# Ten buffers for result rows, early loads, no bank wait in four sums, and six shared halves behind the pages of a fused RNN and mixture-of-experts kernel

## The edit

- `yl` becomes a ring of 10: five more buffers lie in `x1`, which is free once the tiles are routed and their shared parts are done.
- The loads of tiles 5 to 9 come right behind the last page's loads in the queue; those of tiles 10 to 15 in pairs just ahead of the stores of tiles 3, 4 and 5. The store of tile 3 is put behind the last scatter.
- `last_sum` of tiles 6 to 9 no longer waits for a normalisation of tiles 0 to 6; from tile 10 on the wait stays.
- AFTER is 6: the last three shared halves that stood between pages move behind the last page, six in all.
- The output buffers `yn` are four instead of three.
- The inverse root of tile 5 is computed on GpSimd, as for the later tiles, and not by Newton steps on VectorE.

```diff
     PAD_AT, PAGES_FROM = 277, 250
     SWITCH = 280
     LOOK = 4
-    NX, NW, NH, NY, NT, NE, NL, NG, NS, NP, NB = 10, 7, 3, 5, 5, 8, 5, 3, 3, 3, 4
-    APART, FILL, AFTER, BETWEEN = 0, 0, 3, 3
+    NX, NW, NH, NY, NT, NE, NL, NG, NS, NP, NB = 10, 7, 3, 5, 5, 8, 10, 3, 3, 3, 4
+    NYL, NYN = 5, 4
+    APART, FILL, AFTER, BETWEEN = 0, 0, 6, 3
...
     SOON, GAP = 6, 4
+    END_OF_ALL = 10 ** 6
     STORED = [SLOT[UNIT_OF_PAGE[j - 1]]["send"] for j in (EARLY_PAGES, sum(PAGES))]
     SUM_AT = {k: STORED[0] + 4 + GAP * k for k in range(SOON)}
     SUM_AT.update({k: SUM_AT[SOON - 1] + 1 + 2 * (k - SOON) for k in range(SOON, EARLY)})
     SUM_AT.update({k: SUM_AT[EARLY - 1] + 3 * (k - EARLY + 1) for k in range(EARLY, TILES)})
     SUM_SOON = dict(load=-2, add=0, add_too=1, stats=2, stats_too=3, root0=4, root1=5, root2=6, scale=7, norm0=8, norm1=9, store=11)
+    ROOTS = SOON - 1
+    SUM_TURN = dict(root0=END_OF_ALL, root1=END_OF_ALL, root2=END_OF_ALL, rstd=4, scale=6, norm0=7, norm1=8, store=9)
     SUM_LAST = dict(load=-5, add=0, fold=1, add_too=2, stats=3, stats_too=3, rstd=4, scale=6, norm0=7, norm1=8, store=9)
     def sum_slot(k, what):
-        if what == "load" and SOON <= k < EARLY:
-            return SUM_AT[k - NL] + 5
+        if what == "load" and NYL <= k < EARLY:
+            return max(LOAD_AT[-1] + 1, sum_slot(NYL - 1, "load")) + k - NYL
         if what == "load" and k >= EARLY:
-            return SUM_AT[k - NL] + 6
+            return sum_slot((k - EARLY) // 2 + 3, "store") - 1
+        if what == "store" and k == 3:
+            return max(SUM_AT[k] + SUM_SOON[what], STORED[1] + 2)
+        if k == ROOTS and what in SUM_TURN:
+            return SUM_AT[k] + SUM_TURN[what]
         return SUM_AT[k] + (SUM_SOON if k < SOON else SUM_LAST).get(what, END)
     def summed(n, what):
...
         z, hid = [sb(f"z{i}", [P, 2 * PAGE]) for i in range(2)], [sb(f"hid{i}", [P, 2 * PAGE]) for i in range(NH)]
         yp = [sb(f"yp{i}", [P, HALF, D]) for i in range(NY)]
         yl = [weights[:, 0:E, :].rearrange("p e f -> p (e f)")[:, i * 2 * TOK:(i + 1) * 2 * TOK].rearrange(
-            "p (q c d) -> p q c d", q=Q, c=2) for i in range(NL)]
+            "p (q c d) -> p q c d", q=Q, c=2) for i in range(NYL)]
+        yl += [x1[:, 0:5 * 2 * Q, :].rearrange("p r f -> p (r f)")[:, i * 2 * TOK:(i + 1) * 2 * TOK].rearrange(
+            "p (q c d) -> p q c d", q=Q, c=2) for i in range(NL - NYL)]
         passed, jump = ([wp[i][0:1, 0:PAGES[0] * E].rearrange("p (j e) -> p j e", e=E),
                          weights[0:1, 2 * i:2 * i + 2, :].rearrange("p a f -> p (a f)")[:, 0:PAGES[1] * 2 * E].rearrange("p (j e) -> p j e", e=2 * E)]
                         for i in range(2))
         FOLD = 3
         ysum = [sb(f"ysum{i}", [P, Q - FOLD, D]) for i in range(2)]
-        yo, yn = xt[0:4], [xt[4], xn, x1r[0]]
+        yo, yn = xt[0:4], [xt[4], xn, x1r[0], x1r[1]]
         pu = [pb(f"pu{i}") for i in range(2)]
         pm = pb("pm")
...
         evacuated, y_scattered = sem("evacuated"), [sem(f"y_scattered{i}") for i in range(NY)]
         yl_loaded, ysum_ready, yo_ready = [sem(f"yl_loaded{i}") for i in range(NL)], sem("ysum_ready"), sem("yo_ready")
         po_ps = sem("po_ps")
-        out_stored = [sem(f"out_stored{i}") for i in range(3)]
+        out_stored = [sem(f"out_stored{i}") for i in range(NYN)]
         consts_set = sem("consts_set")
         block = ctx.enter_context(nc.Block())
...
         def on_pool(w, turn):
-            return turn - SOON if w == "out" else turn
+            return turn - ROOTS if w == "out" else turn
         def of_sum(k):
...
                         for i in range(NY):
                             last = max(j for j in range(sum(PAGES) if k else EARLY_PAGES) if j % NY == i)
                             sp.wait_ge(y_scattered[i], page_done(last))
+                    if k == NYL:
+                        for b in range(group_of(8), group_of(12) + 1):
+                            sp.wait_ge(xs_scattered[b], scattered(b))
+                        sp.wait_ge(evacuated, SHARED_UNIT[12, 0] + 1)
+                        for tile in range(max(8, APART), 13):
+                            sp.wait_ge(half_kept[tile % NE], 16 * kept_of(tile))
                     wait(sp, ysum_ready, k - NL + 1)
                     wait(sp, po_ps, k - NL + 1 - SOON)
                     sp.dma_start(yl[k % NL][:, :, :, :].rearrange("p q c d -> p (q c d)"),
...
                 for k in summed(n, "store"):
                     i = k
                     sp.wait_ge(normed["out"], i + 1)
-                    sp.dma_start(ov[k], yn[i % 3][:, :, :].rearrange("p q d -> p (q d)")).then_inc(out_stored[i % 3], 16)
+                    sp.dma_start(ov[k], yn[i % NYN][:, :, :].rearrange("p q d -> p (q d)")).then_inc(out_stored[i % NYN], 16)
                 k = event("second", n)
                 if k is not None:
                     sp.wait_ge(normed["mid"], k + 1)
                     sp.dma_start(x1_rows(k, 1), x1_rows(k, 0)).then_inc(second_copied[k % NE], 16)
                     if k >= APART:
                         sp.dma_start(yb[k][:, HALF:Q, :], x1_rows(k, 0)[:, HALF:Q, :]).then_inc(half_kept[k % NE], 16)
-            for i in range(3):
-                sp.wait_ge(out_stored[i], 16 * len(range(i, TILES, 3)))
+            for i in range(NYN):
+                sp.wait_ge(out_stored[i], 16 * len(range(i, TILES, NYN)))
         @block.gpsimd
         def _(g):
...
                     for k in summed(n, f"norm{h}"):
                         i = k
                         if h == 0:
-                            wait(act, out_stored[i % 3], 16 * (i // 3))
+                            wait(act, out_stored[i % NYN], 16 * (i // NYN))
                         for q in (2 * h, 2 * h + 1):
-                            normalize("out", i, lambda q: summed_rows(i, q), yn[i % 3], (q,))
+                            normalize("out", i, lambda q: summed_rows(i, q), yn[i % NYN], (q,))
         @block.vector
         def _(v):
...
                     pe.wait_ge(evacuated, max(SECOND) + 1)
                 pe.wait_ge(yl_loaded[i % NL], 16 * (i // NL + 1))
                 pe.wait_ge(evacuated, max(SHARED_UNIT[k, h] for h in range(HALF)) + 1)
-                wait(pe, normed["out"], i - 3)
+                if i - 4 >= SOON:
+                    pe.wait_ge(normed["out"], i - 3)
                 bank = po[i % 4][:, 0:FOLD * D].rearrange("p (q d) -> p q d", q=FOLD)
                 nc.tensor.matmul(bank, ident[:, :], yl[i % NL][:, 0:FOLD, 0, :], start=True, stop=False)
                 nc.tensor.matmul(bank, ident[:, :], yl[i % NL][:, 0:FOLD, 1, :], start=False, stop=False)
```

## The computation

```python
xn = layernorm(x, ln_w, ln_b)
u = xn @ Ws.T + bs + xn @ Wi.T + bi
h = tanh(h @ A.T + u_t)                      # scan over 256 steps, N = 16
attn = (H @ Wo.T + bo) * sigmoid(xn @ Wg.T + bg) + x
x1 = layernorm(x + attn)
scores = softmax(x1 @ gate_w.T)              # E = 8 experts
_, idx = top_k(scores + gate_b, 2)           # rw: their scores, 0 elsewhere
h = silu((x1 @ w1 + b1) * (x1 @ w3 + b3))    # D = 128, H = 176, for every expert
y = einsum('te,ted->td', rw, h @ w2 + b2)
z = expert(x1, sw1, sb1, sw3, sb3, sw2, sb2) # the shared expert
out = layernorm(x1 + y + z)
```

## Baseline

| | us |
|---|---|
| median of 3 runs | 516.27 |
| lowest and highest | 514.13, 516.61 |
| the profiled execution, its own time | 516.03 |
| its span in the profile | 514.3 |
| TensorE busy | 449.9 (87%) |
| VectorE busy | 346.4 (67%) |
| ScalarE busy | 335.8 (65%) |
| GpSimd busy | 299.7 (58%) |
| DMA queue q1 | 42.1% of 16 engines' span |

### Its profile

How to read it: one execution, slowest core, us unless ns; L and a number is a source line. 1 busy time by engine, 2 the same in 40 slices (tenths; PEclk the granted TensorE clock), 3 DMA queues, 4 the chain that set the end, 5 groups by cost and what they waited for, 6 DMA issues and landing times. The chain is left out here.

```text
span 514.3 us, 11179 instructions
## 1 busy us (share of the span) xinstructions
PE 449.9 (87%) x2842; PEld 350.8 (68%) x2842; DVE 346.4 (67%) x1562; ACT 335.8 (65%) x870; POOL 299.7 (58%) x331
## 2 busy tenths in 40 slices
PE   4869999999999988789798997789999999999591
PEld 3546766666666666577697886668888888776250
DVE  5454689898988989764767773345544468778772
ACT  3645777777777776464575665457677777777454
POOL 4100003777676766575677777777766577767232
PEclk9987999999999999888998999899999999999986
DMA  3663112333333222586465676567776587882472
GB/s 111 135 225 108 62 36 84 94 97 99 93 99 95 74 78 75 149 256 189 119 173 162 172 196 187 145 189 220 226 203 198 165 275 250 293 293 74 163 246 102
DMA packets 58228, 79.81 MB, mean 155 GB/s; under 512 B 11182, under 2 KB 37803, under 8 KB 58166
## 3 DMA queue, kind: packets, MB, share of 16 engines
q1 hardware_dynamic: 49516, 62.17, 42.1%
q0 software_dynamic: 8640, 16.93, 9.4%
q10 hardware_dynamic: 10, 0.00, 0.0%
HBM read 47.85 MB, written 25.84 MB: 143 GB/s over the span
## 5 line engine op out<-in xcount | busy, mean ns | idle before, releaser
L598 POOL DMA_INDIRECT ys<-yp,xp x142 | 143.0, 1007 | 59.4 <-issue 37.6
L591 POOL DMA_INDIRECT xs<-x,place_i x128 | 124.5, 973 | 58.4 <-issue 23.3
L672 ACT ACTIVATE hT<-pu,bu 16x32 f32<-16x32 f32 x256 | 78.6, 307 | 60.5 <-PE pu L1369 56.2
L663 ACT ACTIVATE hid<-z 128x512 f32<-128x512 f32 x103 | 64.7, 628 | 68.3 <-DVE z L1096 68.3
L1369 PEld LDWEIGHTS pu<-hT,aT 128*66 128x66 f32 x512 | 54.2, 140 | 57.7 <-ACT hT L672 52.1
L1369 PE MATMUL pu<-hT,aT 128*66 128x32 f32 x512 | 78.7, 241 | 11.6 <-ACT hT L672 11.3
L579 POOL TENSOR_TENSOR rstd_in<-ve_in,neghalf 128x4 f32<-128x4 f32 x16 | 16.4, 1026 | 66.6 <-DVE ve_in L806 66.5
L1091 DVE SCALAR_TENSOR_TENSOR z<-p,wp,t3a 128x256 f32<-128x256 f32 x52 | 25.1, 483 | 41.6 <-ACT t3a L651 36.0
L1315 PE MATMUL py<-wp,hid 128*128 128x128 f32 x208 | 43.5, 291 | 7.9 <-DVE yp L1117 5.0
L1308 PE MATMUL ph<-xpT,wp 128*128 128x256 f32 x142 | 43.6, 389 | 6.2 <-DVE z L1096 6.1
L1315 PEld LDWEIGHTS py<-wp,hid 128*128 128x128 f32 x208 | 33.4, 194 | 18.2 <-DVE yp L1117 8.9
(11 more groups left out here) (294 smaller groups left out, 1061.7 us busy)
## 6 DMA issues: line engine op xcount, KB each, us to landing
wp<-packed SPq DMA_DIRECT2D x71, 320.0 KB, 3.5
xp<-xs SPq DMA_DIRECT2D x71, 130.0 KB, 2.9
weights<-ys SPq DMA_DIRECT2D x16, 512.0 KB, 5.0
xt<-in_L_attn_x SPq DMA_DIRECT2D x16, 256.0 KB, 3.1
x<-x SPq DMA_DIRECT2D x16, 256.0 KB, 2.7
packed<-weights SPq DMA_DIRECT2D x1, 2560.0 KB, 8.6
ys<-yp,xp POOLq DMA_INDIRECT x142
yb<-x SPq DMA_DIRECT2D x16, 128.0 KB, 2.8
```

The lines of the kernel that those rows point to most:

```text
L591: g.indirect_dma_start(out=xs[:, :], out_offset=bass.IndirectOffsetOnAxis(ap=place_i[b % NB][:, c, t * Q + q:t * Q + q + 1], axis=0), in_= ...
L598: g.indirect_dma_start(out=ys[:, :], out_offset=bass.IndirectOffsetOnAxis(ap=xp[j % NX][:, h, DEST:DEST + 1].bitcast(int32), axis=0), in_= ...
L663: nc.scalar.activation(hid[u % NH][:, :], z[u % 2][:, :], ACT.Silu).then_inc(hid_ready, 1)
L672: nc.scalar.activation(hT[k % 2][0:N, c], pu[k % 2][0:N, c], ACT.Tanh, bias=bu[:, 0:1]).then_inc(h_ready, 1)
```

## Forecast, written ahead of the run

Behind the pages TensorE was taken to set the pace, though not full. Gaps of 1.90 and 3.67 us plus 1.77 us of slow clock gave 7.3 us; less 1.7, 516.3 became 510.7 us, range 507.5 to 514.5.

## Measured

Change in run time: -1.1%.

The changed kernel takes 510.36 us (median of 5 runs, 509.12 to 510.98), the kernel before 514.23 us (median of 5, 513.34 to 516.61). The ratio is 0.989, with a 95% interval of 0.9854 to 0.9926: faster by about 1%.

What follows compares the result with a forecast made beforehand.

Steps and rivals of the forecast that it cites:

- The total: Whole kernel: 7.3 us gained less 1.7 us given back is 5.6 us, so 516.3 becomes 510.7 us; faster 0.80.
- both gaps would go with the wait: TensorE ahead of the steady sums: idle times of 1.90 and 3.67 us at sums 8 and 9 vanish without the wait.
- The clock term: TensorE behind the second gap: granted clock falls, six pairs of matmuls take 5.64 us instead of 3.87, costing 1.77 us.
- Three more shared halves behind the pages: Behind the last page: bring page, scatter and last loads forward three units of about 3 us, landing while TensorE works.
- their idle time: Units behind the pages, one set of banks: TensorE idles 0.55 us each, so three more lose up to 1.7 us.
- The other way: Stores four to six queue behind large loads, normalisations wait for their buffers, gaps return, plus 1.7 us: 518 us; slower 0.07.

## Looking back

### Why the prediction was right

**The main cause.** Two parts of the change together make all of the gain that the runs can show: four sums on TensorE no longer wait for earlier normalisations, and the inverse root of tile 5 is computed on GpSimd instead of by Newton steps on VectorE. The second part also moves tile 5's shift and normalisation one slot earlier and its store two slots, ahead of tile 6's. With these two parts alone in the kernel before, the time fell to 0.990 (0.9884 to 0.9917) of it; the whole change gives 0.989 (0.9854 to 0.9926). Taking the wait away alone gives nothing: 1.0005 (0.9964 to 1.0046). With everything but the wait's removal, the kernel stood at 0.9965 (0.9925 to 1.0005). The root alone, with nothing else changed, wasn't run.

**The total was right, the way to it only in part.** I forecast 5.6 us less from 516.3, or 510.7 us. Measured were 510.36 us and 5.7 us by the ratio (1 - 0.989 = 1.1% of 514.23 us); the two medians differ by 3.9 us. That the total came out so well is in part luck: a part that I gave no price supplied what the wait's removal didn't. The sum itself has a slip that changes nothing: 3.87 us hold six pairs of matmuls of 0.65 us, not twelve.

**The step that failed: both gaps would go with the wait.** I counted 1.90 + 3.67 us of TensorE's idle time as cost of the wait in sums 8 and 9, with 1.77 us of slower clock behind them, and took back only 1.7 us for other things. The idle time was named rightly: it ended with a normalisation on ScalarE. But those normalisations are a chain that runs on, tile by tile, through VectorE and ScalarE, and sums 10 and 12 depend on it whatever the sums before them do. With only the wait gone, sums 8 and 9 ran at once, and TensorE stood 4.60 us before sum 10, for the normalisation of tile 6. Before sum 12 it stood again, for that of tile 8, and ScalarE had waited 4.13 us to begin it: the output buffer was still held by tile 5's store, which was issued behind tile 6's. In the kernel before ScalarE had been idle there for 4.15 us, the last 1.2 us of them for the store alone. So sum 12 started 17.88 us behind the last shared half, as against 17.90 before, and from the last shared half to the last sum it took 25.05 us, as against 25.07. I should have asked for the later sums too: when will tiles 6 and 8 be normalised?

**What shortened the chain** was the part that the prediction didn't mention. The Newton steps of tile 5 are eight small operations, 1.3 us together, on an engine that is busy for 6.73 of 8 us there (474 to 482 us, with the wait alone taken away), and each stands in program order among other tiles' work. Tile 5's shift, the last operation of VectorE before ScalarE can normalise the tile, came 5.05 us behind tile 4's. With the root on GpSimd, and the shift one slot earlier, it is 3.46 us; about 1.3 us of the difference are the steps and 0.4 us the slot, less 0.1 us of idle time. This makes the gap before sum 10 1.56 us shorter (4.60 to 3.04). The clock held behind it in that run, where sum 10 takes 2.01 us instead of 3.56. And tile 5's store was issued 3.5 us earlier, counted from the last shared half, so that the gap before sum 12 went too: sums 11 and 12 take 3.87 us instead of 5.54. Together that is 1.55 + 1.55 + 1.67 = 4.77 us, the whole difference of 25.05 to 20.28 us. The three don't add up freely: as long as tile 5's store holds sum 12, an earlier sum 10 or a faster clock gains nothing. How much an earlier store alone would give, with the Newton steps left in, wasn't run.

**The clock term was right in size**, but it isn't tied to one gap. Behind gaps of 2.76, 3.67 and 4.60 us the granted clock fell between its two levels, 2.4 and 1.2 GHz, and the matmuls there took 1.5 to 1.7 us longer than the same ones behind a gap at full clock. Behind 3.04 us it held, in a kernel with three output buffers and in another with four; behind 3.05 us it fell in a kernel with four. The Trainium skill, "TensorE: Matmul & The Clock Gate", Part 1 (The HAM clock gate), says that the chip's window of observation runs free of the kernel, so that the place of a transition varies. The place does vary here: the first pair behind the gap of 2.76 us is slow already (1.62 us, as against 0.88), but behind 3.05 us only the third is. No run shows why the clock fell in one kernel and held in another behind the same gap. The whole change has its one gap at 2.11 us, and there the clock stayed at 1.00.

**Three more shared halves behind the pages** were to bring the last loads forward, and they did, from 476.92 to 467.52 us, but nobody waited for these loads: with three halves the rest of the change gives 0.9901, and with five row buffers and the old order of loads 0.9903. I priced their idle time at up to 1.7 us. The waits of TensorE for the halves rose from 0.9 to 1.3 us in the trace, and with three halves the gap before sum 10 is 0.9 us longer (3.04 against 2.11); on the whole it comes to nothing that the runs can show.

**The other way didn't come.** My case for a slower kernel was that late stores hold up the normalisations. In the whole change no normalisation waits for a store in the last stretch; there ScalarE waits for VectorE's shifts alone. It was the kernel before that had such a wait, ahead of the normalisation of tile 8, and I had overlooked it.

### What to carry to other kernels

When a wait ends with another engine's work, look at the next instructions that depend on the same work before you count the wait as gain. If they depend on it too, the gap only moves, and the engine that makes the result has to be relieved with it. Follow the chain through the stores as well: a buffer that is stored late holds up the engine that fills it next, and here one store behind another in the queue was enough.

Small operations on an engine that is nearly full add up on the chain that runs through it: eight Newton steps of 0.15 to 0.2 us each were 1.3 of the 1.6 us that one tile's result came later. And a gap on TensorE can cost more than its length, by the clock behind it: here 1.5 to 1.7 us more in four traces, and nothing in the other four.

### What the runs showed of the hardware

Three kernels had the same gap on TensorE (3.04, 3.04 and 3.05 us, each ending 9.24 us behind the last shared half), and only one of them lost clock behind it. It differs from one of the other two in one output buffer, and that buffer isn't the cause, since the third kernel has it too and kept its clock. One trace isn't enough to price a gap of this length: what it costs behind it was 0 in two and 1.7 us in the other.
